# Attention stage: mask products on 64 by 64 tiles, and the engines' order rearranged across images

## What was changed

Each mask product of 128 partitions becomes products on 64 by 64 tiles of the array: four at once, for two heads, two key halves and two query halves, in two passes, the second with the two heads exchanged, and a semaphore between the passes. The masks are built for these tiles. The order of work of TensorE, ScalarE, VectorE, GpSimd and SyncE within an image is rearranged; the convolution runs two images ahead, the second normalisation and the gate two images behind, and the routing three. The 32-bit copies of the expert weights are loaded by SyncE, the 16-bit ones still by GpSimd. Behind the last image the rest of the last three images' routing remains. The diff is cut to its core; the order of GpSimd and SyncE and the last lines of each engine change in the same way.

```diff
 ORDER = (2, 3, 1, 0)
+PAIRS = ((2, 3), (1, 0))
...
-            mask_a = sa("mask_a", [P, HEADS, 2, P], F16)
-            mask_t = sa("mask_t", [P, P], F16)
+            mask_a = sa("mask_a", [P, HEADS, T, HALF], F16)
+            mask_t = sa("mask_t", [P, HALF], F16)
...
-            sp.wait_ge(s["conv"], 2)
+            load_x(2)
             strips(1)
-
-            def store(n):
+            load_txt(1)
+
+            def stage_in(e, nth):
+
+                need(sp, s["w_lo"], 4 * nth)
+                a1, a3, a2 = (sw1, sw3, sw2) if e == E else (w1[e], w3[e], w2[e])
+                d = stage
+                for dst, src in ((d[:, 0:NW].rearrange("p (k n) -> p k n", k=KC), a1.rearrange("(k p) n -> p k n", p=P)),
+                                 (d[:, NW:2 * NW].rearrange("p (k n) -> p k n", k=KC), a3.rearrange("(k p) n -> p k n", p=P)),
+                                 (d[:, 2 * NW:2 * NW + 2 * C].rearrange("p (k n) -> p k n", k=2), a2[0:2 * P].rearrange("(k p) n -> p k n", p=P)),
+                                 (d[0:HLAST, 2 * NW + 2 * C:2 * NW + 3 * C], a2[2 * P:])):
+                    sp.dma_start(dst, src).then_inc(s["w_in"], 16)
+
+            def store_h1(n):
                 need(sp, s["h1s"], n + 1)
                 sp.dma_start(h1_d[n], h1[:, :, :]).then_inc(s["h1_out"], 16)
...
+            stage_in(E, 0)
+            stage_in(0, 1)
+
+            def body(i, par, back1, back2, back3, last):
+                if back2:
+                    store_h1(i - 2)
+                if i + 2 < B:
                     gray_out(i + 2)
+                if i + 3 < B:
+                    load_x(i + 3)
+                if i + 2 < B:
                     strips(i + 2)
-                if back1:
-                    store(i - 1)
+                    load_txt(i + 2)
+                if back2:
+                    store_x2(i - 2)
+                if i + 1 < E:
+                    stage_in(i + 1, i + 2)
 
             images(sp, body)
...
+            def mask_round(pair, source, first):
+
+                for half, g in enumerate(pair if first else pair[::-1]):
+                    r = slice(HALF * half, HALF * (half + 1))
+                    for f in range(2):
+                        o = ps[HALF * f:HALF * (f + 1), g, 0:N].rearrange("p (t w) -> p t w", t=T)[:, :, r]
+                        last = nc.tensor.matmul(o, ident_h[r, r], source(r, g, f), start=first, stop=False, skip_group_check=True)
+                return last
+
             def smax(n, q):
 
                 c, pr = q // 2, q % 2
-                for at, g in enumerate(ORDER):
-                    need(pe, s["exp"], 8 * n + 2 * q - 1 + at // 2)
-                    nc.tensor.matmul(ps[:, g, 0:P], ident_h[:, :], mask_a[:, head_of(q, g), 0, :], start=True, stop=False, skip_group_check=True)
-                    nc.tensor.matmul(ps[:, g, P:N], ident_h[:, :],
-                                     mask_a[:, head_of(q, g), 1, :].rearrange("p (a w) -> p a w", a=1).to_broadcast([P, T - 1, P]),
-                                     start=False, stop=False, skip_group_check=True)
+
+                def source(r, g, f):
+                    m = mask_a[r, head_of(q, g)]
+                    return m if f == 0 else m[:, 1:2].to_broadcast([HALF, T, HALF])
+                for at, pair in enumerate(PAIRS):
+                    need(pe, s["exp"], 8 * n + 2 * q - 1 + at)
+                    mask_round(pair, source, True).then_inc(s["mask"], 1)
+                for at, pair in enumerate(PAIRS):
+                    pe.wait_ge(s["mask"], 16 * n + 4 * q + at + 1)
+                    mask_round(pair, source, False)
                 for t in range(T):
                     for f in range(2):
                         n0 = t * P + HALF * f
@@ -539,18 +578,16 @@
                                                     k_h[r, c, lo:n0 + HALF], start=False, stop=True, skip_group_check=True)
                 last.then_inc(s["smax"], 1)
 
-            def masks(heads):
-
-                for g in heads:
-                    nc.tensor.matmul(ps[:, g, 0:N], ident_h[:, :], mask_t[:, :].rearrange("p (a w) -> p a w", a=1).to_broadcast([P, T, P]),
-                                     start=True, stop=False, skip_group_check=True)
-
             def masks_and_turn(n, q):
 
-                pe.wait_ge(s["mx"], 8 * n + 2 * q + 1)
-                masks((2, 3))
-                pe.wait_ge(s["mx"], 8 * n + 2 * q + 2)
-                masks((0, 1))
+                def source(r, g, f):
+                    return mask_t[r, :].rearrange("p (a w) -> p a w", a=1).to_broadcast([HALF, T, HALF])
+                for at, pair in enumerate(PAIRS):
+                    pe.wait_ge(s["mx"], 8 * n + 2 * q + 1 + at)
+                    mask_round(pair, source, True).then_inc(s["mask"], 1)
+                for at, pair in enumerate(PAIRS):
+                    pe.wait_ge(s["mask"], 16 * n + 4 * q + 2 + at + 1)
+                    mask_round(pair, source, False)
                 for t in range(T):
                     last = nc.tensor.matmul(ps[:, t, N:512], mx[:, q % 2, t, :], ident_h[:, :], start=False, stop=True, skip_group_check=True)
                 last.then_inc(s["mxT"], 1)
...
+            def project(n):
+                pe.wait_ge(s["aol"], 2 * n + 2)
+                by_rows(aoT_h, aoT_l, projT_h, projT_l, s["pj"])
+
+            def front_x2(n):
+                pe.wait_ge(s["xn2"], n + 1)
+                turn_rows(xn2[:, n % 2], s["xT2"])
+
+            def lows(n, c):
+                pe.wait_ge(s["q_lo"], 4 * n + 2 * c + 2)
+                pe.wait_ge(s["k_lo"], 2 * n + c + 1)
+
+            def highs(n, c):
+                pe.wait_ge(s["q_hi"], 4 * n + 2 * c + 2)
+                pe.wait_ge(s["k_hi"], 2 * n + c + 1)
 
             conv(0, 0)
             conv(0, 1)
             pe.wait_ge(s["edge"], 2)
             front_x(0)
             pe.wait_ge(s["xTl"], 1)
+            qk(0, 0)
             qk(0, 2)
-            qk(0, 0)
-            pe.wait_ge(s["k_lo"], 1)
-            pe.wait_ge(s["q_lo"], 2)
-            qk(0, 3)
-            qk(0, 1)
-            pe.wait_ge(s["q_hi"], 2)
             pe.wait_ge(s["consts"], 16 * N_CONST)
             pe.wait_ge(s["consts2"], 16 * N_CONST2)
 
-            def body(i, par, back1, back2, last):
-
+            def body(i, par, back1, back2, back3, last):
+
+                highs(i, 0)
                 smax(i, 0)
                 if back1:
                     attend(i - 1, 3, 0)
-                pe.wait_ge(s["k_lo"], 2 * i + 2)
-                pe.wait_ge(s["q_lo"], 4 * i + 4)
-                value(range(T))
+                lows(i, 0)
+                if back1 and not last:
+                    pe.wait_ge(s["edge"], 2 * i + 4)
+                qk(i, 1)
+                qk(i, 3)
                 masks_and_turn(i, 0)
                 if back1:
                     attend(i - 1, 3, 1)
                 scores(i, 0)
+                lows(i, 1)
+                value((0, 1))
+                if back3:
+                    position(i - 3)
+                value((2,))
+                if not back1:
+                    pe.wait_ge(s["vaug"], 2)
+                    conv(1, 0)
+                    conv(1, 1)
+
+                smax(i, 1)
                 pe.wait_ge(s["vaug"], 2 * i + 2)
+                attend(i, 0, 0)
+                if back3:
+                    pe.wait_ge(s["pp"], i - 2)
                 if back2:
-                    position(i - 2)
-                if not last:
-                    conv(i + 1, 0)
-
-                smax(i, 1)
-                attend(i, 0, 0)
-                if back2:
-                    pe.wait_ge(s["pp"], i - 1)
-                if not last:
-                    conv(i + 1, 1)
+                    front_x2(i - 2)
                 masks_and_turn(i, 1)
                 attend(i, 0, 1)
                 scores(i, 1)
-                if not last:
-                    pe.wait_ge(s["edge"], 2 * i + 4)
+                if back2:
+                    pe.wait_ge(s["x2l"], i - 1)
                 if back1:
-                    pe.wait_ge(s["aol"], 2 * i)
-                    by_rows(aoT_h, aoT_l, projT_h, projT_l, s["pj"])
-
-                pe.wait_ge(s["q_hi"], 4 * i + 4)
+                    project(i - 1)
+
+                highs(i, 1)
                 smax(i, 2)
                 attend(i, 1, 0)
                 if back1:
                     pe.wait_ge(s["h1"], 2 * i)
+                else:
+                    pe.wait_ge(s["edge"], 4)
                 if not last:
                     front_x(i + 1)
                 masks_and_turn(i, 2)
@@ -686,41 +738,40 @@
                 scores(i, 2)
                 if not last:
                     pe.wait_ge(s["xTl"], i + 2)
-                    qk(i + 1, 2)
-                    qk(i + 1, 0)
+                if back2:
+                    gate(i - 2)
 
                 smax(i, 3)
                 attend(i, 2, 0)
+                if back2:
```

(280 more changed lines are left out.)

18 lines of the change are left out of this document (7 added, 11 removed).

## The program it belongs to

```python
gray = jnp.einsum('bchw,c->bhw', x, w)[:, None]            # x: (16, 3, 256, 256)
edges = conv(gray, scharr)                                  # two 3x3 filters
h = concatenate([sqrt(square(edges)).sum(axis=1) / 2, txt], axis=1)   # (16, 384, 256)
q, k, v = split_heads(layernorm(h) @ qkv_w.T + qkv_b)       # 16 heads of 16
attn = q @ k.T * SCALE + slopes * (m - n)
attn = where(abs(m - n) >= 64, -inf, attn); attn = where(m > n, -inf, attn)
h = h + (softmax(attn) @ v) @ proj_w.T + proj_b
xf = layernorm(h)
scores = softmax(xf @ gate_w.T); _, idx = top_k(scores + gate_b, 2)
h = h + sum_of_the_two_experts(xf, idx, scores) + shared_expert(xf)
# an expert: silu((x @ w1 + b1) * (x @ w3 + b3)) @ w2 + b2, hidden size 352
```

## Where the time went without the edit

| what | value |
|---|---|
| median of 3 runs | 1247.06 us (1244.61 to 1248.08) |
| profiled execution, its span | 1251.71 us, 1250.0 us |
| PE, DVE, ACT, POOL busy over the span | 1047.3, 797.3, 624.1, 532.6 us |
| PE, DVE, ACT, POOL busy in 200 to 300 us | 79.78, 64.94, 45.65, 66.07 us |
| the same in 400 to 500 us | 87.25, 73.96, 56.57, 47.85 us |
| PE, DVE busy in 640 to 700 us | 36.15, 31.15 us |
| PE busy, granted clock in 700 to 1250 us | 506.20 us, 0.96 |

### Profiler output for the unedited kernel

How to read it: one execution, slowest core, us unless ns; L and a number is a source line. 1 busy time by engine, 2 the same in 40 slices (tenths; PEclk the granted TensorE clock), 3 DMA queues, 4 the chain that set the end, 5 groups by cost and what they waited for, 6 DMA issues and landing times.

```text
span 1250.0 us, 54169 instructions
## 1 busy us (share of the span) xinstructions
PE 1047.3 (84%) x21450; PEld 826.4 (66%) x21451; DVE 797.3 (64%) x1951; ACT 624.1 (50%) x1409; POOL 532.6 (43%) x604
## 2 busy tenths in 40 slices
PE   2688777887788889889876169999999999999997
PEld 2456555555556666656654059999999999866664
DVE  4435766666667777767764536666666666567776
ACT  2255434535544556555443046666666666554443
POOL 5636656755854444554233301111111111167675
PEclk9989988989999999999998579999999999999998
DMA  8734445443612334322211242222222222356664
GB/s 236 166 91 108 112 132 143 115 113 120 171 51 84 110 121 121 112 74 79 74 58 53 105 127 84 83 79 82 81 81 84 84 84 84 111 173 205 209 216 156
DMA packets 115624, 142.87 MB, mean 114 GB/s; under 512 B 11340, under 2 KB 94966, under 8 KB 115318
## 3 DMA queue, kind: packets, MB, share of 16 engines
q1 hardware_dynamic: 90230, 85.76, 22.5%
q0 software_dynamic: 25216, 54.46, 16.1%
HBM read 92.58 MB, written 52.47 MB: 116 GB/s over the span
## 4 chain that ended last, share of the span: by engine, by line
PE 58%; DVE 14%; issue 9%; ACT 8%; POOL 7%; DMA 2%; SPq 1%; DVEq 0%; ACTq 0%; POOLq 0%
PE ps L261 15%; PE ps L263 14%; PE ps L262 14%; DVE mx L1162 5%; PE ps L572 4%; PE ps L592 4%; ACT prob L889 3%; PE ps L545 3%; DVE q_l L1146 2%; PE ps L739 2%; ACT q_h L877 1%; POOL stage L1542 1%; POOL w_h L1543 1%; PE ps L492 1%; ACT hs L988 1%
## 5 line engine op out<-in xcount | busy, mean ns | idle before, releaser
L261 PE MATMUL ps<-xe_h,w_h 128*128 128x256 f16 (+1 forms) x672 | 184.2, 274 | 1.4 <-DVE xe_l L1401 1.0
L263 PE MATMUL ps<-xe_h,w_l 128*128 128x256 f16 (+1 forms) x672 | 183.8, 274 | 0.0
L262 PE MATMUL ps<-xe_l,w_h 128*128 128x256 f16 (+1 forms) x672 | 183.8, 274 | 0.0
L979 ACT ACTIVATE u<-ps,bias 128x256 f32<-128x256 f32 (+3 forms) x216 | 107.2, 496 | 142.7 <-PE ps L263 141.7
L1396 DVE TENSOR_TENSOR hT_l<-hs,hT_h 128x256 f16<-128x256 f32 (+3 forms) x216 | 98.0, 454 | 123.1 <-ACT hs L988 119.8
L1487 POOL TENSOR_TENSOR one_p<-zero 128x1 f32<-128x1 f32 x103 | 19.9, 193 | 340.4 <-DVE yo L1408 305.6
L261 PE MATMUL ps<-w_h,hT_h 128*128 (+3 forms) x480 | 132.0, 275 | 8.4 <-DVE hT_l L1396 8.1
L1389 DVE SCALAR_TENSOR_TENSOR prd<-ps,bias,u 128x256 f32<-128x256 f32 (+3 forms) x216 | 110.3, 511 | 41.3 <-ACT u L979 26.5
L263 PE MATMUL ps<-w_h,hT_l 128*128 (+3 forms) x480 | 131.4, 274 | 0.0
L262 PE MATMUL ps<-w_l,hT_h 128*128 (+3 forms) x480 | 131.2, 273 | 0.0
L1519 POOL TENSOR_TENSOR aoT_l<-aof,aoT_h 128x384 f16<-128x384 f32 x32 | 29.2, 911 | 232.3 <-ACT aoT_h L902 232.3
(11 more groups left out here) (224 smaller groups left out, 2856.7 us busy)
## 6 DMA issues: line engine op xcount, KB each, us to landing
xg<-xs_scratch SPq DMA_DIRECT2D x56, 256.0 KB, 3.0
ys_scratch<-yo POOLq DMA_DIRECT2D x56, 256.0 KB, 2.9
strip<-gray_scratch SPq DMA_DIRECT2D x96, 144.0 KB
xin<-in_x_dram SPq DMA_DIRECT2D x32, 384.0 KB, 5.0
h_scratch<-h SPq DMA_DIRECT2D x16, 384.0 KB, 2.5
x_scratch<-x SPq DMA_DIRECT2D x16, 384.0 KB, 3.5
x2c<-x_scratch SPq DMA_DIRECT2D x16, 384.0 KB, 3.5
h1c<-h_scratch SPq DMA_DIRECT2D x16, 384.0 KB, 3.1
```

The costliest lines, as they stand in the source:

```text
L261: nc.tensor.matmul(out_ap, lh, rh, start=start, stop=False)
L262: nc.tensor.matmul(out_ap, lh, rl, start=False, stop=False)
L263: return nc.tensor.matmul(out_ap, ll, rh, start=False, stop=stop)
L979: nc.scalar.activation(u3[0:m, o, 0:width], ps[0:m, 2 * o, 0:width], ACT.Identity, bias=bias).then_inc(s[nm + "u3"], 1)
```

## Forecast, written ahead of the run

TensorE, with a chain round TensorE, VectorE and ScalarE once per four-head round, was taken to bound the attention stage; 1247 - 30 (masks) - 30 (order) + 6 (tail) = 1193 us, range 1160 to 1230 us.

## On the chip

The edit cost 5.8% of the run time.

The changed kernel takes 1322.53 us (1320.36 to 1324.73) against 1247.57 us for the kernel before in the same comparison: 1.0579 times as long, interval 1.0501 to 1.0657, some 75 us slower.

A forecast was written before the change was run, and what follows sets the result against it.

The forecast's parts named there:

- The masks: Attention stage: tiled mask products take 1.5 us a round, 96 us over 64 rounds, off TensorE; a third counted, 30 us.
- The price of the old masks: TensorE's time for full-width masks in attention: 1.0 us a round on the key side, 1.5 us on the query side.
- The order: Attention stage: the new order gives VectorE and ScalarE longer to clear the shared banks; 30 us gained over the stage.
- The waits that the prediction counted: TensorE's waits for q's low part and the normalised rows: 33.7 us in 540 us, most of which should go.
- The tail: Behind the last image: routing three images behind leaves more to do there; 6 us given back.
- The way to a slower time that was named: Attention and tail: tiles do not overlap, 20 us; old waits return elsewhere; tail adds 8 us: 1275 us; slower, chance 0.10.

## Afterwards

### Why the prediction was wrong

It said 1193 us, 54 us faster; the kernel came to 1322.5 us, 75 us slower. What made it slower: the tiled masks (full-width masks put back alone in the changed kernel: 33 us less) and one place in ScalarE's order (moved alone: 23 us less). With both put back and the expert weights loaded earlier as well the kernel took 1257.4 us, 65 of the 75 us less. The 9 us beyond 33 + 23 are the weights (5 us alone, not told apart from none) and what the places cost together. The routing left behind the last image takes 10 us more (from the last exponentials to the first expert tile 59.7 us in place of 49.9 us), and the rounds start 9 us earlier.

How masks and order cost the time shows in TensorE's clock, for which the prediction had no term. From the first to the last exponentials the changed kernel takes 686 us in place of 620 us. TensorE was at half clock, 1.2 GHz, for 178 us of them in place of 55 us, and busy for 157 us of these in place of 48 us. As its products take about twice as long there, that is some 54 of the 66 us, an estimate; the time in which TensorE is not busy grew from 111 to 128 us. The tiled masks bring more time at half clock in either order (alone in the old order 92 us in place of 55 us; in the new order 178 us in place of 113 us with full-width masks), and full-width masks cut into as many products do not (51 us). No run held the clock, so its part is worked out and not shown by a change; which property of the tiled masks brings the falls stays open.

**The masks: 30 us gained was forecast, 26 us lost was measured for the tiled masks alone, in the old order.** The prediction took 1.5 us of TensorE a round off the masks, 96 us, and counted a third of it. Two steps failed. The price of the old masks was too high: the query side was put at 1.5 us a round by adding two rows of products that overlap in time; together they fill 0.84 us, so the masks took 1.8 us a round and not 2.5 us. And half the columns are not half the time: sixteen 64 by 64 products took 0.64 us at full clock, hardly less than the 0.65 us of the four full-width ones on the key side and the 0.76 us of the eight on the query side. A full-width product of 384 columns took 0.16 us, so four tiles of 192 columns side by side should have taken 0.08 us and took 0.16 us. So TensorE's busy time for masks fell only from 1.8 to 1.6 us a round, and there was next to nothing to gain.

The path got longer besides: behind the last maximum stand 12 tiled products and the turn, 0.63 + 0.27 us, where two full-width products and the turn took 0.50 + 0.17 us. In images without weight loads that is 0.8 us an image, 13 us in 16 images by an estimate; added up over all rounds the traces show 7 us. The number of products costs too: full-width masks cut into 32 products a round, with the same columns and nearly the same path, took 1260.3 us, 12 us more than the kernel before. How the 26 us divide among path, number of products and clock is not shown; by the same estimate as above the clock has 19 us, and the shares overlap.

The Trainium skill, "TensorEngine Tiling (Array Packing)", section "Tiling Modes", lists four independent tiles of 64 by 64 that work in parallel; here sixteen products show about half of that. The same section says that a change of tiling mode drains TensorE. The trace agrees as far as it goes: the three 128-wide turn products take 0.27 us behind the tiles and 0.17 us behind full-width masks.

**The order: 30 us gained was forecast, nothing was gained.** The waits that the prediction counted (for the low part of q and the normalised rows, 33.7 us) did go. The step that failed was to count a wait that goes as time gained, without looking for what takes its place. ScalarE works in its fixed order: with the normalisation of the next image ahead of round 1's maxima, and that normalisation behind VectorE's factors, the scores waited up to 2.3 us once an image, 29.0 us in 600 us. And the clock added to it: in one image of the trace it was 0.50 from 418.0 us, 0.5 us before the end of that wait, to 421.4 us, and the projection behind it ran at 0.21 us a product instead of 0.11 us. Of the 34 falls of the clock in the changed kernel's rounds, 11 come in or just behind this wait and 17 in or just behind a pause of 0.9 us or more that no other engine ended; the kernel before has 11 falls in all. With the normalisation moved behind the exponentials the projection's products fell from 20.4 to 15.5 us in 400 us and the kernel took 1299.3 us.

The Trainium skill, "TensorE: Matmul & The Clock Gate", section "What's actually happening", calls the halved clock the default, which TensorE's own activity lifts; the trace agrees, 1.00 and 0.50 being the levels of the granted clock and a wait or pause of TensorE standing at or just before the 28 falls named above.

**Even with that put right the new order brought no time in the attention stage.** With the masks, ScalarE's order and the weights put back, the last exponentials start at 674.7 us, against 674.3 us before, though the first start 8 us earlier; so the rounds take 8 us longer. By the trace's records of images 9 to 14 the time from the last maximum to the turned maxima is 1.5 us on average over the four rounds there, against 0.9 us before (in round 3 2.6 against 0.7 us): q and k products of the next image now stand between the two. The time from a round's scores to its maxima is shorter for it, 0.6 us against 1.1 us. The waits were exchanged, not removed.

**The tail: 6 us was forecast, 10 us measured.** Right in kind, short in size; that the rounds would start 9 us earlier was not counted. The expert stage was untouched, as said.

**The way to a slower time that was named** (tiles that do not overlap, 20 us, and a longer tail, 1275 us) comes near to what the masks did: the tiles overlapped by half and TensorE's time for the masks stayed. That the tiled masks alone took 1274.7 us is luck, since the 1275 us have the tail and the waits of the new order in them. It was priced without the order's own new wait and without the clock, and so got a chance of a tenth.

### What to carry to other kernels

When engines work in a fixed order, count for each step that is moved what now stands ahead of the result that the next engine waits for; a move that clears one wait can put a slower step (here 1.6 us of normalisation that itself waits) ahead of a short one on the path. Busy times of rows whose instructions overlap must not be added; ask for the busy time of both together before a gain is priced. Look at how many products stand behind the last releaser, not only at how many there are. A wait of TensorE can cost more than its length, through the products that run at half the clock behind it.

### What was not expected of the hardware

TensorE pauses in the middle of a block of like products, where no semaphore stands: 3.09 us between the 25th and the 26th recorded product of a convolution. In the rounds of the changed kernel 39 of 40 pauses over 0.15 us that no other instruction ended end 1.15 to 1.7 us after a 16 KB packet of the instruction queue landed, 62 us in all; six of those in the convolution are 3.1 to 5.4 us long, and there the packet set out only after the pause had begun, while expert weights were moving. Cutting the kernel before's masks into 32 products a round raised them from 29 to 44 us. The Trainium skill, "Runtime: NRT & Kernel Launch", section "Instruction fetch mechanics", says that the program comes in 16 KiB blocks whose cost is mostly hidden; the block size agrees, and behind 39 of the 141 such packets in these rounds the cost was not hidden.
